# A decoder layer on one core: an opening by single token tiles

**Trace summary.** The page is one execution under the profiler, slowest core; times in us unless marked ns, Lnnn a source line. Parts: engine busy times, 40 slices in busy tenths (PEclk is TensorE's granted clock), DMA queues, the critical chain, the costliest instruction groups (busy, mean ns, idle before and its releaser), DMA issues.

```text
span 543.8 us, 10041 instructions
## 1 busy us (share of the span) xinstructions
PE 538.0 (99%) x3399; PEld 482.6 (89%) x3399; DVE 405.8 (75%) x779; ACT 350.6 (64%) x1029; POOL 136.1 (25%) x199
## 2 busy tenths in 40 slices
PE   8999999999999999999999999999999999999997
PEld 7888888888888888899888888899988889999996
DVE  5688667776777888865586899857557888885687
ACT  3777667777656656667666665757766666566723
POOL 3533386242110003533020002523201000352301
PEclk9999999999999999999999999999999999999999
DMA  8989983345224332237324232135422515336001
GB/s 257 285 253 279 299 281 106 111 146 160 70 78 136 98 97 69 79 98 213 119 67 137 77 117 78 47 122 167 134 61 75 169 59 151 85 121 193 1 2 40
DMA packets 61827, 69.81 MB, mean 128 GB/s; under 512 B 4496, under 2 KB 46928, under 8 KB 61776
## 3 DMA queue, kind: packets, MB, share of 16 engines
q1 hardware_dynamic: 61776, 69.17, 40.7%
HBM read 58.61 MB, written 14.74 MB: 135 GB/s over the span
## 4 chain that ended last, share of the span: by engine, by line
PE 94%; DVE 4%; ACT 1%; issue 1%; POOL 0%; ACTq 0%; POOLq 0%; DVEq 0%
PE bank_s L1302 10%; PE bank_v L1196 5%; PE bank_v L1198 5%; PE bank_v L1197 5%; PE bank_q L1198 5%; PE bank_q L1197 5%; PE bank_q L1196 5%; PE bank_o L1198 5%; PE bank_o L1196 5%; PE bank_o L1197 5%; PE bank_k L1196 5%; PE bank_k L1198 5%; PE bank_k L1197 5%; PE bank_c L1311 3%; PE bank_c L1313 3%; PE bank_x L1393 2%
## 5 line engine op out<-in xcount | busy, mean ns | idle before, releaser
L532 POOL TENSOR_TENSOR shared<-ctx_T 128x256 f32<-128x256 f32 (+7 forms) x128 | 71.5, 592 | 218.6 <-DVE ln L902 161.3
L622 ACT ACTIVATE probs<-bank_s,neg_max 128x128 f32<-128x128 f32 x256 | 90.4, 367 | 44.2 <-DVE neg_max L847 44.0
L640 ACT ACTIVATE vals_hi<-v_sb 128x512 fp32r<-128x512 f32 x63 | 39.8, 631 | 50.3 <-DVE v_sb L871 50.1
L871 DVE TENSOR_TENSOR v_sb<-bank_c,v_sb 128x512 f32<-128x512 f32 x64 | 44.0, 688 | 37.5 <-PE bank_c L1313 36.7
L863 DVE TENSOR_TENSOR probs_lo<-probs,probs_hi 128x512 fp32r<-128x512 f32 x64 | 48.5, 757 | 31.6 <-ACT probs_hi L630 31.4
L1196 PE MATMUL bank_o<-wo_hi,vals_hi 128*128 128x256 f32 x252 | 71.0, 282 | 0.0
L1198 PE MATMUL bank_o<-wo_hi,vals_lo 128*128 128x256 f32 x252 | 70.6, 280 | 0.0
L1197 PE MATMUL bank_o<-wo_lo,vals_hi 128*128 128x256 f32 x252 | 70.6, 280 | 0.0
L847 DVE TENSOR_REDUCE neg_max<-bank_s 128x4 f32<-128x512 f32 x64 | 44.1, 689 | 34.5 <-PE bank_s L1302 33.6
L1302 PEld LDWEIGHTS bank_s<-arena 128*128 128x128 f32 x512 | 65.4, 191 | 3.0
L1302 PE MATMUL bank_s<-arena 128*128 128x128 f32 x512 | 67.4, 274 | 0.0
(11 more groups left out here) (256 smaller groups left out, 1332.4 us busy)
## 6 DMA issues: line engine op xcount, KB each, us to landing
w_hi<-split_weights SPq DMA_DIRECT2D x52, 256.0 KB, 2.6
w_lo<-split_weights SPq DMA_DIRECT2D x52, 256.0 KB, 2.9
taps<-toeplitz_rows SPq DMA_DIRECT2D x56, 192.0 KB, 3.5
w_raw<-in_L_attn_w_qkv SPq DMA_DIRECT2D x32, 128.0 KB, 3.5
split_weights<-w_hi SPq DMA_DIRECT2D x16, 256.0 KB, 3.2
split_weights<-w_lo SPq DMA_DIRECT2D x16, 256.0 KB, 3.4
arena<-in_x SPq DMA_DIRECT2D x8, 256.0 KB, 4.5
shared<-in_L_attn_w_qkv SPq DMA_DIRECT2D x8, 256.0 KB, 4.2
```

The lines of the kernel that those rows point to most:

```text
L532: last = nc.gpsimd.tensor_tensor(o, k_i, k_j, ALU.mult)
L622: last = nc.scalar.activation(probs[:, b], bank_s[:, b * SEQ:(b + 1) * SEQ], ACT.Exp, bias=neg_max[:, h % 2, b:b + 1], accum_out=row_sum[: ...
L640: nc.scalar.activation(vals_hi[:, :], v_sb[:, h % VBUF], ACT.Copy).then_inc(vals_hi_ready, 1)
L871: nc.vector.tensor_tensor(v, bank_c[:, :], v, ALU.mult).then_inc(vals_ready, 1)
```

**Starting point.**

- time, median of 3 runs: 545.43 us (544.73 to 545.48)
- the profiled execution: 545.55 us
- its span: 543.8 us
- TensorE matmul busy: 538.0 us (99%)
- VectorE busy: 405.8 us (75%)
- ScalarE busy: 350.6 us (64%)
- GpSimd busy: 136.1 us (25%)
- granted TensorE clock: 1.0

**Reference program.**

```python
x = x + attention(layernorm(x), w_qkv, w_o)                    # 16 sequences of 128 tokens, width 256, 16 heads of 128
x = x + long_conv_mixer(ctx_2048, layernorm(x), ssm_kernel, D)
x = x + layernorm(x) @ binarised(ffn_weight).T + bias
# layernorm(x) = (x - mean) / sqrt(var + 1e-5) over the last axis
# attention: q, k, v = h @ w_qkv; softmax(q k^T / sqrt(128)) v per head; then @ w_o
```

**Patch.** x of group 0 is loaded in three pieces (tile 0, tile 1, tiles 2 and 3), and head 0's weights are issued from ScalarE's queue. VectorE takes the statistics of tiles 0 and 1 as each lands, and those of tiles 2 and 3 before it normalises tiles 0 and 1. It finishes the moments of tiles 2 and 3 afterwards, then makes w_lo, and then normalises tiles 2 and 3. TensorE runs 9 dummy matmuls of 128 columns in plain float32, turns tile 0 and tile 1 singly, and runs the eight products of half 0 with xT_hi before it turns half 1. The three dummies between the two halves are gone.

```diff
@@ -254,6 +254,7 @@
         minus_mean_ready, shift_ready = sem("minus_mean_ready"), sem("shift_ready")
         tail_lin, tail_y = sem("tail_lin"), sem("tail_y")
 
+        first_tile_loaded, first_tile_ready = sem("first_tile_loaded"), sem("first_tile_ready")
         consts_ready, pad_zeroed, pad_ready = sem("consts_ready"), sem("pad_zeroed"), sem("pad_ready")
         lin_step, lin_ready = sem("lin_step"), sem("lin_ready")
         prep_hi_ready, prep_ready = sem("prep_hi_ready"), sem("prep_ready")
@@ -475,8 +476,9 @@
                         load_taps(g, (8, 9))
                     store_y(kind, g)
 
-            load_x(0)
-            load_raw(0)
+            for b in range(2):
+                sp.dma_start(x_in[:, b], x_dram[0, :, b]).then_inc((first_tile_loaded, x_loaded[0])[b], 16)
+            sp.dma_start(x_in[:, 2:4], x_dram[0, :, 2:4]).then_inc(x_loaded[1], 16)
             load_prep(0)
             load_raw(1)
             load_prep(1)
@@ -796,6 +798,8 @@
                                          tile_bank[b][:, 0:KC * P].rearrange("p (c t) -> p c t", c=KC),
                                          ACT.Copy).then_inc(tail_hi, 1)
 
+            for m in range(2):
+                act.dma_start(w_raw[:, 0, m], w_dram[m, :, :, 0:HD]).then_inc(w_loaded[0], 16)
             act.wait_ge(w_loaded[0], 32)
             nc.scalar.activation(w_hi[:, 0], w_raw[:, 0], ACT.Copy).then_inc(w_hi_ready, 1)
             xT_high(0)
@@ -1171,15 +1175,38 @@
                 sum_y((2,), tile_lin[2], x2)
                 sum_y((3,), tile_lin[3], x2)
 
-            ln1_moments(0, 0)
-            ln1_moments(0, 1)
-            ln_normalise(0, 0, x_in, 0)
-            ln_normalise(0, 0, x_in, 1)
+            def first_stats(b):
+                return nc.vector.bn_stats(stats[:, 0, b], x_in[:, b])
+
+            def first_moments(s):
+
+                dve.wait_ge(ln_stats[0], s + 1)
+                for b in range(2 * s, 2 * s + 2):
+                    last = nc.vector.bn_aggr(mv[:, 0, b], stats[:, 0, b])
+                last.then_inc(ln_mv[0], 1)
+                dve.wait_ge(ln_mv[0], s + 1)
+                nc.vector.tensor_scalar(veps[:, 0, 2 * s:2 * s + 2], mv[:, 0, 2 * s:2 * s + 2, 1], EPS, None,
+                                        ALU.add).then_inc(ln_var[0], 1)
+
+            dve.wait_ge(first_tile_loaded, 16)
+            first_stats(0)
+            dve.wait_ge(x_loaded[0], 16)
+            first_stats(1).then_inc(ln_stats[0], 1)
+            first_moments(0)
+            dve.wait_ge(x_loaded[1], 16)
+            first_stats(2)
+            first_stats(3).then_inc(ln_stats[0], 1)
+            dve.wait_ge(ln_rstd[0], 1)
+            for b in range(2):
+                nc.vector.tensor_scalar(ln[:, b], x_in[:, b], mv[:, 0, b, 0:1], rstd[:, 0, b:b + 1], ALU.subtract,
+                                        ALU.mult).then_inc((first_tile_ready, ln_ready[0])[b], 1)
+            first_moments(1)
             dve.wait_ge(w_hi_ready, 1)
             nc.vector.tensor_tensor(w_lo[:, 0].rearrange("p m c n -> p (m c n)"),
                                     w_raw[:, 0].rearrange("p m c n -> p (m c n)"),
                                     w_hi[:, 0].rearrange("p m c n -> p (m c n)").bitcast(F32),
                                     ALU.subtract).then_inc(w_ready, 1)
+            ln_normalise(0, 0, x_in, 1)
             xT_low(0)
             prep_low(0)
             group("first", 0, False)
@@ -1252,6 +1279,7 @@
                 for m in range(2):
                     for c in range(KC):
                         nc.tensor.matmul(bank_qk[m][:, t], w_lo[:, 0, m, c], xT_hi[:, c, t], start=False, stop=False)
+                transpose_second_half()
                 pe.wait_ge(xT_ready, 1)
                 for m in range(2):
                     for c in range(KC):
@@ -1338,19 +1366,32 @@
                                  wo_hi[:, h], wo_lo[:, h], h == 0 and b % 2 == 0, h == HEADS - 1 and b % 2 == 1)
                 last.then_inc(att_done, 1)
 
-            def warm(count, o=bank_s):
+            def warm(count):
 
                 for _ in range(count):
-                    nc.tensor.matmul(o[:, :], one_r[:, :].to_broadcast([P, P]),
-                                     one_r[:, :].to_broadcast([P, 512]), start=True, stop=True)
-
-            def transpose_next_x(g, warming=(0, 0)):
+                    nc.tensor.matmul(bank_s[:, 0:P], one[:, :].to_broadcast([P, P]), one[:, :].to_broadcast([P, P]),
+                                     start=True, stop=True)
+
+            def transpose_next_x(g):
 
                 for s in range(2):
-                    warm(warming[s])
                     pe.wait_ge(ln_ready[0], 2 * g + s + 1)
-                    after(pe, qk_ready[s], g * HEADS)
-                    transpose_half(s, o=xT_bank[g > 0][s]).then_inc(xT_done, 1)
+                    pe.wait_ge(qk_ready[s], g * HEADS)
+                    transpose_half(s, o=xT_bank[1][s]).then_inc(xT_done, 1)
+
+            def transpose_first_half():
+
+                for b in range(2):
+                    pe.wait_ge((first_tile_ready, ln_ready[0])[b], 1)
+                    for c in range(KC):
+                        last = nc.tensor.transpose(bank_v[:, (2 * c + b) * P:(2 * c + b + 1) * P],
+                                                   ln[:, b, c * P:(c + 1) * P], ident[:, :])
+                last.then_inc(xT_done, 1)
+
+            def transpose_second_half():
+
+                pe.wait_ge(ln_ready[0], 2)
+                transpose_half(1, o=bank_x).then_inc(xT_done, 1)
 
             def back_to_tokens(tiles, o=bank_x):
 
@@ -1556,8 +1597,10 @@
                 linear_tiles((2,), (tile_lin[2][:, 0:DM],), True)
                 linear_tiles((3,), (tile_lin[3][:, 0:DM],), True)
 
+            pe.wait_ge(consts_ready, 1)
+            warm(9)
             pe.wait_ge(consts_ready, 4)
-            transpose_next_x(0, (12, 3))
+            transpose_first_half()
             project_first_half()
             group("first", 0, False)
             for g in range(1, LAST):
```

**Estimate beforehand.** The bound was taken to be a chain crossing four engines while TensorE runs only dummies. Half 0 gains 1.4 us, half 1 loses 1.1, so head 0's v starts some 0.3 us earlier: 545.0 us, 544.0 to 545.9 in 8 of 10 cases.

**Outcome.** Slower: a run takes 0.89% more time than it did.

The changed kernel takes 549.80 us (median of 6 runs, 549.46 to 550.84) beside 545.11 us for the kernel before on the same chip: ratio 1.0089, 95% interval 1.0079 to 1.0099. It is slower by 4.7 us. The profiled execution took 549.78 us with a span of 548.0 us, 4.2 us above the span before.

A forecast was written before the change was run, and what follows sets the result against it.

The forecast's parts named there:

- no change as the likeliest: Whole kernel: time within 0.2% of before, chance 0.59; faster by over 0.2% 0.28, slower 0.13.
- The first half gains 1.4 us: Opening, half 0: xT_hi ends about 1.4 us earlier, near 7.1; 0.4 earlier statistics, 0.5 normalising first, 0.5 tile-wise turns.
- The second half gives 1.1 us back: Opening, half 1, turned behind eight products: second xT_hi ends about 2.2 us behind the first, not 1.1, losing 1.1.
- The strongest other side: Opening: dummy gaps halve the first products' pace, 1 us more, and, or else, w lands near 6.5; ends near 546.0 us.
- Whatever the opening gives should stay to the end: After the opening: TensorE waits for nobody for long once head 0 is under way, so the program shifts by the gain.

**Why the prediction was wrong.**

The prediction was 545.0 us with a range of 544.0 to 545.9, and no change as the likeliest; the kernel takes 549.80 us beside 545.11. **The main cause is that head 0's weights, issued on ScalarE's queue beside x, made the third load of x late.** It took 4.8 us from issue to landing, and 2.9 with the weights put back behind it on SyncE's queue; putting them back there, and nothing else, brought the kernel to 547.32 us, which is 2.5 of the 4.7 us. With TensorE's gaps filled by dummies as well the median was 546.34 us, another 1.0 us, though the traces of these two kernels differ by only 0.1 us in the start of head 0's v. The last 1.1 us, to 545.20 us for the kernel before on the same chip, remained: there v still started 0.86 us later than before, with the eight products between the two turns and the dummies in the way of the first, and a matmul of the convolution waited 0.3 us at some 366 us. The move of the weights harms only in the changed kernel: made in the kernel before, it gave 545.44 us, no measured difference.

- **"The first half gains 1.4 us": this step failed.** It counted 0.5 us for normalising tiles 0 and 1 ahead of the second moments. But the code takes the statistics of tiles 2 and 3 before that, and I took it for granted that they would be there; the move of head 0's weights beside x had no term in the sum. VectorE stood idle for 1.78 us until 6.43 us, with rstd of tiles 0 and 1 ready at 5.45. The first xT_hi ended 0.47 us later than before and not 1.4 us earlier. With the weights back on SyncE's queue it ended 0.85 us earlier (7.64 against 8.49), as ScalarE made w_hi first, from 6.53 on, when the weights were there; with dummies added it ended 0.58 us earlier (7.91). No run reached 1.4.
- The Trainium skill, page "DMA: Bandwidth & Descriptors", section "Issuing engines are not separate DMA queues", says that transfers issued from different engines run on the same 16 DMA engines and interleave. The runs agree: with the weights on ScalarE's queue the third load took 3.6 to 4.9 us in four profiled runs, and 2.9 and 3.0 us in the two with the weights behind it.
- **"The second half gives 1.1 us back": right in kind, short in size for the kernel as it is.** With loads and clock mended, the second xT_hi ended 2.41 us behind the first; I had said 2.2. In the changed kernel it was 4.67 us: the eight products took 2.05 us, where they take 1.2 at full clock, and the second normalisation took 2.46 us.
- **That second normalisation was no term of the sum.** The new order puts it behind w_lo, and w_lo is what GpSimd waits for before it splits head 1's weights. So nothing keeps the two apart, and both began when GpSimd had made rstd of tiles 2 and 3, at 9.3 us. With GpSimd held back it took 0.74 us. The Trainium skill, page "SBUF — State Buffer", section "Who interferes with whom", counts this kind of VectorE instruction, a tensor_scalar, among those that can contend with GpSimd for the pair of ports they share, and says: "Whoever issues first gets the shared pair for the whole instruction". The trace agrees as far as it goes: GpSimd's split began at 9.30 us, the normalisation at 9.37, and it took 2.46 us against 0.74, while GpSimd's two instructions took 1.03 and 1.27 us, as they did without it (1.04 and 1.28).
- **The strongest other side was named in part.** I had said that gaps between the short dummies could let the first products run at half pace, for 1 us more. That was right: with the gaps filled and nothing else the kernel gained 1.0 us (548.77 us). But I ended that case near 546.0 us, with the weights still landing near 6.5 us. In the changed kernel they were split from 4.12 us on, and x's third load came late.
- "Whatever the opening gives should stay to the end" held for what the opening lost: v of head 0 began 3.9 us later in the trace and the span is 4.2 us longer. The other 0.3 us came from a new wait of a convolution matmul near 369 us.

Not isolated: how much of the 2.5 us of the queue's move goes through VectorE's wait and how much through the collision with GpSimd. The run with GpSimd held back (547.93 us) had an earlier third load, with nothing in the loads changed. With GpSimd held back and the gaps filled as well, and the weights left on ScalarE's queue, it took 548.44 us, but there the dummies held up the first turn, so the late load's own price can't be read from it. The move back also put the loads of wv and wo, which follow x on SyncE's queue, 1.0 us later (3.14 us in place of 2.12), and no run moves those alone. To normalise tiles 0 and 1 ahead of the wait for the third load was not tried.

**What to carry to other kernels.**

Ask of a load that is moved to another queue whose bytes it will delay, and look at the first instruction that waits for those: an engine works in program order, so a late operand of the second half can hold up the first, as it did on VectorE here (1.78 us idle). A gain in the first half of a pipeline is only worth what it leaves at the last piece that the next stage needs; here, with the load in time and the gaps filled, the turn of half 1 behind eight products cost 1.32 us, where half 0 had won 0.58. Dummies that look idle may be cover: with more of them the granted clock didn't fall, which was worth about 1.0 us, and the 12 long ones ran until about 7.2 us, long enough that a slower load of x (3.5 us in place of 2.8) cost nothing. So before they are thinned out, compare their end with the latest landing of what they wait for.

**What the runs showed of the hardware that was not expected.**

- With nothing changed in the loads, the third load of x, beside the weights on the other queue, landed after 4.8, 4.9, 3.6 and 4.0 us in four profiled runs. These four runs took 549.78, 549.13, 547.28 and 547.82 us. One of these kernels spread from 546.98 to 550.30 us in 5 runs; whether the load's landing did that is not shown, as only one of the five has a trace.
- A pair of normalisations, of a 128x256 tile each, took 0.72 to 0.74 us without GpSimd's splits beside it, and 2.46 us beside GpSimd's two splits of weights. VectorE's wv_lo took 0.68 us without them, and beside one 1.55 us in the kernel before and 1.67 us with the weights back and the gaps filled.
- A mean granted clock of 1.00 doesn't mean that TensorE ran at its upper level from the start. Before, 12 dummies of 512 columns took 5.49 us, 0.46 us each, while the records of that stretch read 1.00; the steady 512-column matmuls of the same trace start 0.23 us apart. The same 16 short dummies took 5.69 us in one run and 6.74 us in another, both at a recorded 1.00. Of the four runs with the weights put back, the two with a mean record of 1.00 took 547.9 us and the two with 0.997 took 546.6 and 546.7; the cause is open.
